# Halves of x and context in natural layout, 64-row projections, and order tables of their own for the first and last pairs

## The chip, the cores and the metric

The kernel runs on one core of a Trainium2 chip. Its five engines are TensorE (PE in the rows, PEld for its weight loads), VectorE (DVE), ScalarE (ACT), GpSimd (POOL) and SyncE (SP, which here only issues DMAs). The metric is the device time of one execution in microseconds (us), lower is better; profiles are of one execution.

## The reference

There are 32 batches of 64 tokens with 512 features. `x` is normalized and attends to `ctx_4096` over the feature axis (512 by 512 per batch); a gated residual follows, and then a feed-forward part that picks one of every 32 rows of `w1` and `w2t` by an argmax over a low-rank product.

```python
def reference(x, ctx, g_xattn, g_ffn, Wq, bq, Wk, bk, Wv, bv, gamma, c1_w, c2_w, w1, w2t):
    Q = layernorm(x)                                   # (32, 64, 512)
    q = einsum('oc,bcn->bon', Wq, Q) + bq              # 32 channels
    k = einsum('oc,bcn->bon', Wk, ctx) + bk            # 32 channels
    v = einsum('oc,bcn->bon', Wv, ctx) + bv            # 64 channels
    attention = softmax(einsum('bcn,bcm->bnm', q, k))  # 512 x 512 a batch
    x = x + tanh(g_xattn) * (gamma * einsum('bcm,bnm->bcn', v, attention) + ctx)
    xf = layernorm(x)                                  # (2048, 512) tokens
    inter = xf @ c1_w.T @ c2_w.T                       # rank 16, 1792 wide
    idx = argmax within each block of 32               # 56 rows a token
    h = relu(w1[idx] . xf)
    return x + tanh(g_ffn) * (h @ w2t[idx])
```

## The kernel before

Two batches make a pair (128 partitions by 512), so there are 16 pairs; two pairs make a tile of 256 tokens for the feed-forward part, so there are 8 tiles. To keep the accuracy, nearly every operand of a matmul is split in a high half (rounded) and a low half (what the rounding left), and products are made of the halves.

For pair p the steps are: `load` (DMA of x and ctx), `stats`, `stats_sum`, `power`, `xn` (the normalized x, on ScalarE), `xn_high` and `xn_low` (its halves, ScalarE and GpSimd), `ctx_high` and `ctx_low` (the same for the context), `proj_q`, `proj_k`, `proj_v` (TensorE), `q_high`, `q_low`, `k_high`, `k_low`, `v_scale`, `v_high`, `v_low`, four times `energy`, `energy_max`, `energy_exp`, `p_high`, `p_low`, DMA transposes (`turn_high`, `turn_low`, `turn_v`), `weigh_high` and `weigh_low` (attention times v, for one batch at a time), `recip` and its way through DRAM, `normed`, `residual`, `res_stats`, `res_sum`, `res_power`, `y_high`, `y_low`, `y`, `turn_x2`, `rank` (product with c1), `rank_split`, four times `mask` (product with c2) and `pick` (the argmax as a mask), and `turn_mask`. A tile then runs `up` (28 half units of w1), `relu`, `h_low`, `down` (28 units of w2), `store` and `send`. At the start the weights come in: `w1_scale`, `w1_high`, `w1_low`, `turn_w1` for the 14 blocks of w1 (through a `stage` of 6 slots), `c1_scale`, `c1_turn`, `c1_high`, `c1_low`, `c2_high`, `c2_low`, then `w2_max` and later `w2_high`, `w2_low` for the 14 blocks of w2.

The order on each engine is written out: `plan()` sorts all steps by a number ("beat"), and each engine walks the list and runs the steps that it has. A beat sets only the order; when a step runs is decided by the semaphores that it waits for. `PAIR_ITEMS` with `PAIR_AT`, `TILE_ITEMS` with `TILE_AT` and `WEIGHT_ITEMS` hold the beats: one table for all pairs, one for all tiles.

For q the operand `xs[:, b, :]` of batch b holds the high half of x on that batch's 64 partitions and the low half on the other 64. So one 128-row matmul with `wqh` (W stacked twice) takes high and low at once, and a second one with `wql` (W's low half, zero on the other rows) adds the third product:

```python
for b in range(2):
    mm(o[:, b, :], wqh[:, :], xs[:, b, :], start=True, stop=False)
    last = mm(o[:, b, :], wql[:, b, :], xs[:, b, :], start=False, stop=True)
```

k is made in the same way from `cs`, and v with four matmuls into one bank. This layout makes ScalarE and GpSimd write each half in two instructions of 64 partitions, as the low half has to cross to the other 64. PSUM has a ring of two tiles (`ring`, two banks each) for q, k, v and the energies, one bank for the weighing (`psA`), one for rank and masks (`psM`) and two for up and down (`psF`).

Of the kernel before, what the change touches and what calls it, by code (L numbers as in the profile page):

```python
# [44 lines left out]
PAIR_ITEMS = [(-29.9, "load"), (-22.7, "ctx_high"), (-15.5, "ctx_low"), (-13, "power"), (-10, "stats"),  # L45
              (-8.1, "stats_sum"), (-7.8, "z_ctx"), (-6.9, "xn_low"), (-5.1, "xn"), (-2.9, "z_add"),
              (-2.8, "xn_high"), (-1.1, "proj_q"), (0.4, "proj_k"), (1, "q_high"), (1.6, "k_high"), (2.2, "q_low"),
              (2.9, "k_low"), (3.6, "proj_v"), (3.8, "energy", 0), (5.2, "turn_high", 0), (5.3, "v_scale"),
              (5.5, "energy_max", 0), (5.9, "v_low"), (6.1, "energy", 1), (10.1, "v_high"),
              (10.9, "energy_exp", 0), (11.2, "energy_max", 1), (11.3, "turn_v"), (11.4, "p_high", 0),  # L50
              (12.6, "p_low", 0), (12.7, "turn_low", 0), (13.2, "energy", 2), (16, "energy_exp", 1),
              (18.2, "energy_max", 2), (19.1, "turn_high", 1), (19.3, "p_high", 1), (20.3, "turn_low", 1),
              (20.4, "energy", 3), (21.4, "p_low", 1), (21.9, "energy_exp", 2), (22.2, "energy_max", 3),
              (22.7, "p_high", 2), (23.6, "turn_high", 2), (23.7, "p_low", 2), (24.2, "weigh_high", 0),
              (25.7, "energy_exp", 3), (26, "p_high", 3), (26.3, "recip"), (27.9, "p_low", 3),
              (27.9, "turn_low", 2), (28.7, "recip_out"), (28.9, "turn_high", 3), (29.5, "turn_low", 3),
              (29.8, "weigh_low", 0), (29.9, "recip_in"), (32.5, "weigh_high", 1), (32.5, "weigh_low", 1),
              (36.1, "normed"), (37.1, "residual"), (37.9, "res_stats"), (38.1, "res_sum"), (39.6, "res_power"),
              (39.7, "y_high"), (41.7, "y_low"), (43.1, "y"), (44, "turn_x2"), (50.6, "rank"),
              (50.8, "rank_split"), (51.4, "mask", 0), (52.1, "pick", 0), (53, "mask", 1), (54.8, "pick", 1),  # L60
              (55.2, "mask", 2), (57, "pick", 2), (58.4, "mask", 3), (59.6, "pick", 3), (60, "turn_mask")]
# [1003 lines left out]
```

## Time and profile before

| | |
|---|---|
| median of 3 runs | 637.6 us (637.56 to 638.53) |
| the profiled execution | 637.15 us, span 635.2 us |
| TensorE busy | 522.8 us (82%), 3092 matmuls |
| DVE busy | 477.3 us (75%) |
| ScalarE busy | 339.9 us (54%) |
| GpSimd busy | 217.8 us (34%) |

The span is the time from the first to the last instruction; some 2 us of the execution lie outside it. The end of a matmul in the rows is modelled and overlaps the next one, so what a matmul costs TensorE is read from start to start of neighbours, not from its length.

### The profile page before, as it was taken

To read this page: it belongs to the slowest core of one execution; us is meant where nothing else is said; L and a number is where in the kernel's file an instruction comes from. 1 tells how busy PE (TensorE), PEld (TensorE's weight loads), DVE (VectorE), ACT (ScalarE), POOL (GpSimd) and SP (SyncE) were. 2 spreads that over 40 slices of the span, in tenths; PEclk is the share of its full clock that TensorE was granted. 3 is DMA by queue.
4 is the path that set the end of the run, shared out by engine and by line. 5 is a ranking of instruction groups with operands and counts; after the bars stand their busy time and mean duration, and the time that the engine had idled before them with its cause. 6 is when DMAs were issued, how large, how long until landed. Compare 5 with 4: busy or idle time off the path is not lost.

```text
span 635.2 us, 9249 instructions
## 1 busy us (share of the span) xinstructions
PE 522.8 (82%) x3092; PEld 318.3 (50%) x3092; DVE 477.3 (75%) x710; ACT 339.9 (54%) x584; POOL 217.8 (34%) x183
## 2 busy tenths in 40 slices
PE   0013534647999999999999999999999999999997
PEld 0011212324764576457644864486447644764673
DVE  3799885979788878888888888888888788763210
ACT  0426738584857485748564757575746574520110
POOL 2271317593607060606161515152524252101000
PEclk9997585959999999999999999999999999999999
DMA  8648996794837583658465855575576556741100
GB/s 261 147 99 175 280 227 147 136 209 86 142 79 156 109 151 75 137 120 142 96 126 121 136 113 114 134 135 113 92 156 127 122 99 115 131 84 33 32 1 34
DMA packets 220095, 79.34 MB, mean 125 GB/s; under 512 B 205584, under 2 KB 206224, under 8 KB 220048
## 3 DMA queue, kind: packets, MB, share of 16 engines
q1 hardware_dynamic: 220048, 78.75, 59.0%
q8 instruction: 25, 0.41, 0.3%
q14 instruction: 22, 0.18, 0.1%
HBM read 25.17 MB, written 4.26 MB: 46 GB/s over the span
## 4 chain that ended last, share of the span: by engine, by line
PE 61%; DVE 9%; POOL 4%; DMA 3%; issue 2%; DVEq 0%; POOLq 0%; SPq 0%
PE psF L993 8%; PE psF L994 7%; PE psF L995 7%; PE psF L1009 5%; PE psF L1011 4%; PE psF L1010 4%; PE psA L952 4%; PE psA L943 4%; DMA x<-yh 3%; PE psA L944 3%; POOL cs L436 3%; PE ring L927 3%; PE psM L975 3%; PE psF L990 2%; DVE ph L744 2%
## 5 line engine op out<-in xcount | busy, mean ns | idle before, releaser
L993 PE MATMUL psF<-x,w1s 128*128 128x256 f16 x448 | 122.5, 273 | 0.0
L994 PE MATMUL psF<-x,w1s 128*128 128x256 f16 x448 | 122.1, 273 | 0.0
L995 PE MATMUL psF<-x,w1s 128*128 128x256 f16 x448 | 122.1, 273 | 0.0
L460 POOL TENSOR_TENSOR rrstd<-rrstd,half 128x1 f32<-128x1 f32 x16 | 8.9, 554 | 243.8 <-DVE rrstd L776 235.8
L744 DVE SCALAR_TENSOR_TENSOR ph<-pe,ph 128x1024 f16<-128x1024 f32 x64 | 88.3, 1380 | 5.1 <-ACT ph L582 4.1
L571 ACT ACTIVATE pe<-ring,nmax 128x512 f32<-128x512 f32 x128 | 86.3, 679 | 5.6 <-DVE nmax L734 5.2
L1009 PE MATMUL psF<-w2h,hh 128*128 128x512 f16 x224 | 85.8, 383 | 0.0
L1010 PE MATMUL psF<-w2h,hl 128*128 128x512 f16 x224 | 84.9, 379 | 0.0
L1011 PE MATMUL psF<-w2l,hh 128*128 128x512 f16 x224 | 84.9, 379 | 0.0
L734 DVE TENSOR_REDUCE nmax<-ring 128x2 f32<-128x1024 f32 x64 | 78.0, 1218 | 4.2 <-PE ring L927 3.8
L927 PE MATMUL ring<-ks,qs 128*128 128x512 f32 x128 | 49.9, 472 | 28.8 <-ACT pe L571 19.9
L582 ACT ACTIVATE ph<-pe 128x1024 f16<-128x1024 f32 x64 | 67.5, 1055 | 1.5
L444 POOL TENSOR_TENSOR xs<-xn,xs 64x512 fp32r<-64x512 f32 x32 | 52.0, 1626 | 45.7 <-ACT xs L538 44.3
L611 ACT ACTIVATE hh<-psF 128x512 f16<-128x512 f32 x56 | 33.2, 592 | 60.9 <-PE psF L995 60.7
L436 POOL TENSOR_TENSOR cs<-ct,cs 64x512 fp32r<-64x512 f32 x32 | 54.7, 1709 | 25.2 <-ACT cs L525 22.8
L943 PE MATMUL psA<-pt,vt 128*64 128x512 f16 x128 | 52.0, 406 | 6.7 <-DMA pt<-ph 6.7
L853 DVE SCALAR_TENSOR_TENSOR hl<-psF,hh 128x512 f16<-128x512 f32 x56 | 38.4, 687 | 23.1 <-ACT hh L611 21.7
L796 DVE TENSOR_REDUCE bmax<-psM 128x16 f32<-128x512 f32 x64 | 39.9, 624 | 17.3 <-PE psM L975 15.7
L944 PE MATMUL psA<-pt,vt 128*64 128x512 f16 x128 | 51.3, 401 | 0.0
L993 PEld LDWEIGHTS psF<-x,w1s 128*128 128x128 f16 x448 | 43.9, 98 | 14.2 <-issue 9.3
L803 DVE TENSOR_TENSOR eq<-psM,bmax 128x496 fp8e4<-128x496 f32 x64 | 39.2, 613 | 9.7 <-DVE bmax L796 2.4
L995 PEld LDWEIGHTS psF<-x,w1s 128*128 128x128 f16 x448 | 43.8, 98 | 5.0
(115 smaller groups left out, 977.7 us busy)
## 6 DMA issues: line engine op xcount, KB each, us to landing
stage<-in_w SPq DMA_DIRECT2D x42, 256.0 KB, 3.1
ct<-in_ctx SPq DMA_DIRECT2D x16, 256.0 KB, 3.4
xt<-in_x SPq DMA_DIRECT2D x16, 256.0 KB, 3.1
rows<-spare SPq DMA_DIRECT2D x32, 128.0 KB, 2.9
out<-res SPq DMA_DIRECT2D x16, 256.0 KB, 2.4
pt<-ph SPq DMA_TRANSPOSE x128, 3.3
hl<-in_c SPq DMA_DIRECT2D x1, 896.0 KB, 5.1
hh<-in_c SPq DMA_DIRECT2D x1, 256.0 KB, 5.6
```

Of the source, the lines that this page charges most:

```text
L436: eng.tensor_tensor(cs[lo, b, :], ct[hi, j, :], cs[hi, b, :].bitcast(F32), ALU.subtract).then_inc(s_clo, 1)
L571: act(pe[:, n % ESLOTS, k, :], bank(7 * p + 3 + i)[:, k, :], ACT.Exp, bias=nmax[:, n % 4, k:k + 1], accum_out=ssum[:, p % 4, col:col + 1]) ...
L734: eng.tensor_reduce(nmax[:, n % 4, :], bank(7 * p + 3 + i)[:, :, :], AX_X, ALU.max, negate=True).then_inc(s_emax, 1)
L744: eng.scalar_tensor_tensor(out=ph[:, n % HSLOTS, 1, :, :], in0=pe[:, n % ESLOTS, :, :], scalar=PSC, in1=ph[:, n % HSLOTS, 0, :, :], op0=AL ...
L943: mm(psA[part, :], vt[:, p % 2, c, part], moving(s, 0, c), start=(c == 0), stop=False)
L944: mm(psA[part, :], vt[:, p % 2, NC + c, part], moving(s, 0, c), start=False, stop=False)
L993: mm(o, w1s[:, 0, c, cols], xh, start=False, stop=False)
L994: mm(o, w1s[:, 1, c, cols], xh, start=False, stop=False)
L995: last = mm(o, w1s[:, 0, c, cols], xl, start=False, stop=(c == NC - 1))
L1009: mm(o, hh[:, u, cols], w2h[:, u, :], start=(u == 0), stop=False)
L1010: mm(o, hl[:, u, cols], w2h[:, u, :], start=False, stop=False)
L1011: last = mm(o, hh[:, u, cols], w2l[:, u, :], start=False, stop=(u == NU - 1))
```

## The change

The halves of x and of the context are now kept in natural layout: `xs[:, 0, :]` is the high half of both batches, `xs[:, 1, :]` the low half, so that each half is written by one instruction of 128 partitions. q and k are projected by matmuls of 64 rows: three products (high by high, high by low, low by high) for each of two batches, which take turns, batch 0 on partitions 0 to 63, batch 1 on 64 to 127, each into a PSUM bank of its own. v takes three 128-row matmuls with block-diagonal weights. `c2_low` moves from GpSimd to DVE, the step `all_made` is gone, and the two memsets of the low weights with it. The order tables are new throughout: `PAIR_TABLES` holds one for pair 0, one for pair 1, one for pairs 2 to 14 and one for pair 15; `TILE_TABLES` one for tile 0, one for tiles 1 to 6 and one for tile 7. Nothing else of the arithmetic changes.

```diff
-PAIR_ITEMS = [(-29.9, "load"), (-22.7, "ctx_high"), (-15.5, "ctx_low"), (-13, "power"), (-10, "stats"),
...
+PAIR_FIRST = [(-224.75, "ctx_high"), (-205.2, "stats"), (-197.76, "ctx_low"), (-171.79, "stats_sum"),
...
+PAIR_TABLES = [PAIR_FIRST] + [PAIR_SECOND] + [PAIR_ITEMS] * 13 + [PAIR_LAST]
...
+TILE_TABLES = [TILE_FIRST] + [TILE_ITEMS] * 6 + [TILE_LAST]
...
             def ctx_low(p):
...
-                for b in range(2):
-                    hi, lo = halves(b)
-                    eng.wait_ge(s_chi, 2 * p + b + 1)
-                    eng.tensor_tensor(cs[lo, b, :], ct[hi, j, :], cs[hi, b, :].bitcast(F32), ALU.subtract).then_inc(s_clo, 1)
-                    eng.wait_ge(s_clo, 2 * p + b + 1)
+                eng.wait_ge(s_chi, p + 1)
+                eng.tensor_tensor(cs[:, 1, :], ct[:, j, :], cs[:, 0, :].bitcast(F32), ALU.subtract).then_inc(s_clo, 1)
+                eng.wait_ge(s_clo, p + 1)
...
             def xn_high(p):
                 eng.wait_ge(s_xn, p + 1)
                 wait(eng, s_qps, p)
-                for b in range(2):
-                    hi, _ = halves(b)
-                    act(xs[hi, b, :], xn[hi, :], ACT.Copy).then_inc(s_xhi, 1)
+                act(xs[:, 0, :], xn[:, :], ACT.Copy).then_inc(s_xhi, 1)
...
+            def project(o, wh, wl, v):
+                for k, (w, half_of) in enumerate(((wh, 0), (wh, 1), (wl, 0))):
+                    for b in range(2):
+                        part = slice(b * C, (b + 1) * C)
+                        last = mm(o[:, b, :], w[part, :], v[part, half_of, :], start=(k == 0), stop=(k == 2))
+                return last
 
             def proj_q(p):
-                eng.wait_ge(s_xlo, 2 * p + 2)
+                eng.wait_ge(s_xlo, p + 1)
                 ring_free(eng, 7 * p)
-                o = bank(7 * p)
-                for b in range(2):
-                    mm(o[:, b, :], wqh[:, :], xs[:, b, :], start=True, stop=False)
-                    last = mm(o[:, b, :], wql[:, b, :], xs[:, b, :], start=False, stop=True)
-                last.then_inc(s_qps, 1)
+                project(bank(7 * p), wqh, wql, xs).then_inc(s_qps, 1)
...
-                for b in range(2):
-                    mm(o, wvh[:, b, :], cs[:, b, :], start=(b == 0), stop=False)
-                    last = mm(o, wvl[:, b, :], cs[:, b, :], start=False, stop=(b == 1))
-                last.then_inc(s_vps, 1)
+                mm(o, wvh[:, :], cs[:, 0, :], start=True, stop=False)
+                mm(o, wvh[:, :], cs[:, 1, :], start=False, stop=False)
+                mm(o, wvl[:, :], cs[:, 0, :], start=False, stop=True).then_inc(s_vps, 1)
```

The first place is DVE near the start of the program. Before, this stands in its list from the fourth `w1_scale` on (the first five rows) to the statistics of pair 0 (`stat`, `mv`, `rstd`), after six of the `w1_low` or their scales:

```order
L632 TENSOR_REDUCE rmax<-stage 128x2
L634 TENSOR_SCALAR rmax<-rmax 128x2
L636 TENSOR_SCALAR rexp<-rmax 128x2
L639 TENSOR_SCALAR rscale<-rexp 128x2
L641 TENSOR_SCALAR rinv<-rexp 128x2
L815 SCALAR_TENSOR_TENSOR w<-stage,rscale,w 128x512
L687 BN_STATS stat<-xt 128x6
L694 BN_AGGR mv<-stat 128x2
L696 TENSOR_SCALAR rstd<-mv 128x1
```

Of the changed kernel these are the first rows of DVE after the branch at its head:

```order
L728 CAST wqh<-hh 128x128
L728 CAST wkh<-hh 128x128
L703 TENSOR_TENSOR wql<-hh,wqh 128x128
L703 TENSOR_TENSOR wkl<-hh,wkh 128x128
L763 BN_STATS stat<-xt 128x6
L770 BN_AGGR mv<-stat 128x2
L772 TENSOR_SCALAR rstd<-mv 128x1
L736 CAST wvh<-hh 128x128
L737 CAST tieb<-hh 128x128
L738 TENSOR_TENSOR gated<-sc,tanhs 128x1
```

The statistics of pair 0 have moved ahead of every `w1_scale` and of the casts of the later weights.

The second place is the head of TensorE's list. Before, `c1_turn` (four transposes of c1) comes first, then q, k and v of pair 0 (`xs` and `cs` are the halves of x and context, `ring0` and `ring1` the two PSUM tiles):

```order
L881 MATMUL psM<-idf,hh 128x128 x4
L894 MATMUL ring0<-xs,wqh 128x512
L895 MATMUL ring0<-xs,wql 128x512
L894 MATMUL ring0<-xs,wqh 128x512
L895 MATMUL ring0<-xs,wql 128x512
L903 MATMUL ring1<-cs,wkh 128x512
L904 MATMUL ring1<-cs,wkl 128x512
```

In the changed kernel the same place reads so, and `c1_turn` stands behind the q of pair 1:

```order
L964 MATMUL ring0<-xs,wqh 128x512 x4
L964 MATMUL ring0<-xs,wql 128x512 x2
L964 MATMUL ring1<-cs,wkh 128x512 x4
L964 MATMUL ring1<-cs,wkl 128x512 x2
L996 MATMUL ring1<-ks,qs 128x512 x2
L983 MATMUL ring0<-cs,wvh 128x512
L984 MATMUL ring0<-cs,wvh 128x512
L985 MATMUL ring0<-cs,wvl 128x512
```

Twelve matmuls of 64 rows stand where eight of 128 rows stood, the first energy has moved ahead of v, and v has three matmuls.

The third place is TensorE in the long stage, where a tile's `down` (`psF` from `w2h`, `w2l`) is mixed with a pair's steps. Before, from the first mask to the second (`psM`) and on to k:

```order
L894 MATMUL ring<-xs,wqh 128x512
L895 MATMUL ring<-xs,wql 128x512
L894 MATMUL ring<-xs,wqh 128x512
L895 MATMUL ring<-xs,wql 128x512
L975 MATMUL psM<-c2s,ts 128x512
L1009 MATMUL psF<-w2h,hh 128x512
L1010 MATMUL psF<-w2h,hl 128x512
L1011 MATMUL psF<-w2l,hh 128x512
L903 MATMUL ring<-cs,wkh 128x512
```

In the changed kernel, at about the same place of a tile:

```order
L964 MATMUL ring<-xs,wqh 128x512 x4
L964 MATMUL ring<-xs,wql 128x512 x2
L1080 MATMUL psF<-w2h,hh 128x512
L1081 MATMUL psF<-w2h,hl 128x512
L1082 MATMUL psF<-w2l,hh 128x512
L964 MATMUL ring<-cs,wkh 128x512 x4
L964 MATMUL ring<-cs,wkl 128x512 x2
L1046 MATMUL psM<-c2s,ts 128x512
```

The mask has moved behind k. Further on, the last steps of the pair before and v now stand in this order:

```order
L1046 MATMUL psM<-c2s,ts 128x512
L1021 MATMUL psA<-pt,vt 64x512 x4
L983 MATMUL ring<-cs,wvh 128x512
L984 MATMUL ring<-cs,wvh 128x512
L985 MATMUL ring<-cs,wvl 128x512
L1012 MATMUL psA<-pt,vt 64x512
L1013 MATMUL psA<-pt,vt 64x512
```

Here `psA` rows are the weighing: the four of `weigh_low` for one batch, then v, then the first two of the eight of `weigh_high` for the other batch. A mask and an energy follow before that batch's `weigh_low`, where before `weigh_high` and `weigh_low` of the second batch were neighbours.

## Rows read from the trace of the kernel before

**Rows 1.** Stretches: start:end and length (us), each engine's busy time (instructions), clock, DMA.

```profile
13.00:62.80 49.80, 8.81 (x22) 5.20 (x22) 43.68 (x75) 22.34 (x33) 18.85 (x11) 0.94 0.64 155
62.80:88.00 25.20, 13.82 (x43) 6.59 (x43) 22.86 (x34) 15.50 (x29) 6.41 (x6) 0.72 0.99 255
88.00:151.40 63.40, 30.74 (x108) 15.21 (x109) 49.11 (x69) 41.93 (x71) 44.03 (x34) 0.73 0.77 164
155.50:570.00 414.50, 407.57 (x2544) 254.79 (x2544) 339.02 (x492) 250.06 (x437) 143.27 (x123) 1.00 0.62 120
```

The engines in these rows are, in order: PE, PEld, DVE, ACT, POOL.

**Rows 2.** Timeline of PE, 30 to 176 us: start, length, instruction, [idle before it <-releaser].

```profile
45.11 1.08 PE L881 MATMUL psM<-idf,hh 128*128 128x128 f32 x4 [45.11 <-DVE hh L678]
45.84 0.78 PE L894 MATMUL ring<-xs,wqh 128*128 128x512 f32 x1
...
155.45 0.28 PE L990 MATMUL psF<-eqt,tieb 128*128 128x256 fp8e4 x1
```

**Rows 3.** Timeline of DVE, 0 to 175 us.

```profile
12.96 0.29 DVE L663 CAST wvh<-hh 128x256 fp32r<-128x256 f32 x1 [5.65 <-DMA hh<-in_c]
...
40.78 4.18 DVE L678 TENSOR_SCALAR hh<-hh,rscale 128x512 f32<-128x512 f32 x1
...
62.81 0.74 DVE L815 SCALAR_TENSOR_TENSOR w<-stage,rscale,w 128x512 f16<-128x512 f32 x1
...
88.01 1.08 DVE L755 TENSOR_TENSOR att<-psA,rows 128x512 f32<-128x512 f32 x1
...
150.91 0.42 DVE L803 TENSOR_TENSOR eq<-psM,bmax 128x248 fp8e4<-128x248 f32 x1
```

**Rows 4.** Timeline of POOL, 0 to 60 us.

```profile
40.72 3.95 POOL L475 TENSOR_TENSOR c2s<-hl,c2s 32x1792 fp32r<-32x1792 f32 x1
```

**Rows 5.** DVE's groups, 0 to 151.4 us: count, busy us, mean ns, idle before.

```profile
L734 DVE TENSOR_REDUCE nmax<-ring 128x2 f32<-128x1024 f32 x12 | 14.6, 1215 | 0.0
...
L632 DVE TENSOR_REDUCE rmax<-stage 128x2 f32<-128x1024 f32 x7 | 8.5, 1213 | 0.1
...
L701 DVE SCALAR_TENSOR_TENSOR qs<-ring,bqc,qs 32x1024 fp32r<-32x1024 f32 x4 | 5.1, 1281 | 2.2 <-ACT qs L551 2.2
```

**Rows 6.** Timeline of PE, 330 to 345 us.

```profile
336.84 0.40 PE L895 MATMUL ring<-xs,wql 128*128 128x512 f32 x1
337.07 0.40 PE L894 MATMUL ring<-xs,wqh 128*128 128x512 f32 x1
...
340.23 0.38 PE L1010 MATMUL psF<-w2h,hl 128*128 128x512 f16 x1
340.45 0.38 PE L1011 MATMUL psF<-w2l,hh 128*128 128x512 f16 x1
340.75 1.05 PE L952 MATMUL psA<-pt,vt 128*64 128x512 f16 x4
341.74 0.39 PE L975 MATMUL psM<-c2s,ts 128*128 128x256 f32 x1
```

**Rows 7.** Timeline of PE's weight loads, 45 to 58 us.

```profile
50.48 0.19 PEld L914 LDWEIGHTS ring<-cs,wvh 128*128 128x128 f32 x1 [1.60 <-issue]
50.59 0.19 PEld L915 LDWEIGHTS ring<-cs,wvl 128*128 128x128 f32 x1
```

**Rows 8.** Who waited for whom on PE, 155 to 636 us: us, times, longest.

```profile
PE psM L964 <- DMA x<-yh: 3.5, 5, 1.0
PE psM L975 <- DVE eq L803: 2.7, 7, 1.0
PE psM L975 <- DVE ts L785: 1.9, 10, 0.2
```

**Rows 9.** POOL's groups, 155 to 570 us: count, busy us, mean ns, idle before.

```profile
L436 POOL TENSOR_TENSOR cs<-ct,cs 64x512 fp32r<-64x512 f32 x24 | 42.7, 1777 | 1.9
...
L451 POOL TENSOR_TENSOR res<-res,xt 128x512 f32<-128x512 f32 x12 | 15.2, 1270 | 0.9
```

**Rows 10.** DMA issues: form, count, median us to landing.

```profile
w1s<-w SPq DMA_TRANSPOSE x14, 3.4
```

More of the change, by code:

```diff
@@ L42 @@
 RES = 6
-PAIR_ITEMS = [(-29.9, "load"), (-22.7, "ctx_high"), (-15.5, "ctx_low"), (-13, "power"), (-10, "stats"),
[L46 to L61, printed above, removed]
@@ new lines @@
+PAIR_SECOND = [(-54.45, "ctx_high"), (-51.45, "stats"), (-37.01, "ctx_low"), (-26.61, "stats_sum"),
+               (-26.56, "load"), (-24.52, "power"), (-24.36, "xn"), (-23.75, "xn_high"), (-22.26, "z_ctx"),
+               (-22.21, "xn_low"), (-11.09, "proj_q"), (-5.71, "q_high"), (3.08, "q_low"), (6.87, "z_add"),
+               (7, "proj_k"), (7.17, "k_high"), (7.39, "proj_v"), (8.26, "k_low"), (11.98, "energy", 0),
+               (12.33, "v_scale"), (12.54, "v_high"), (12.85, "energy_max", 0), (15, "energy_exp", 0),
+               (15.31, "v_low"), (15.52, "energy", 1), (17.09, "p_high", 0), (17.4, "energy_max", 1),
+               (17.86, "energy_exp", 1), (17.99, "p_high", 1), (21.57, "turn_high", 0), (22.03, "energy", 2),
+               (22.51, "turn_v"), (22.54, "energy", 3), (22.92, "energy_max", 2), (24.13, "turn_high", 1),
+               (24.16, "p_low", 0), (26.97, "energy_exp", 2), (27.02, "p_low", 1), (28.47, "energy_max", 3),
+               (30.89, "turn_low", 0), (30.94, "weigh_high", 0), (31.59, "turn_low", 1), (32.88, "p_high", 2),
+               (33.11, "energy_exp", 3), (35.26, "weigh_low", 0), (35.29, "p_low", 2), (35.3, "recip"),
+               (35.31, "p_high", 3), (36.18, "turn_high", 2), (38.09, "p_low", 3), (38.38, "turn_high", 3),
+               (40.46, "recip_out"), (41.18, "turn_low", 2), (41.71, "recip_in"), (43.17, "turn_low", 3),
+               (48.26, "weigh_high", 1), (49.31, "weigh_low", 1), (52.17, "normed"), (54.1, "residual"),
+               (55.49, "res_stats"), (55.63, "res_sum"), (56.89, "res_power"), (58.93, "y_high"), (59.98, "y"),
+               (61.09, "y_low"), (62.83, "turn_x2"), (66.62, "rank"), (67.08, "rank_split"), (68.14, "mask", 0),
+               (68.65, "pick", 0), (71.13, "mask", 1), (73.29, "pick", 1), (75.94, "mask", 2), (75.97, "pick", 2),
+               (77.75, "mask", 3), (78.07, "pick", 3), (79.28, "turn_mask")]
@@ new lines @@
+PAIR_ITEMS = [(-29.65, "load"), (-25.5, "ctx_high"), (-21.41, "ctx_low"), (-18.36, "stats"), (-16.64, "stats_sum"),
+              (-12.77, "power"), (-11.59, "xn"), (-10.54, "xn_high"), (-9.99, "xn_low"), (-8.78, "z_ctx"),
+              (-5.88, "proj_q"), (-4.43, "proj_k"), (-3.39, "q_high"), (-2.95, "k_high"), (-1.46, "q_low"),
+              (-0.64, "z_add"), (-0.35, "k_low"), (0.49, "proj_v"), (1.66, "energy", 0), (1.87, "v_scale"),
+              (2.13, "v_high"), (5.59, "energy_max", 0), (6.37, "energy_exp", 0), (7.37, "v_low"),
+              (9.41, "p_high", 0), (11.05, "energy", 1), (13.17, "turn_high", 0), (14.33, "energy", 2),
+              (14.73, "energy_max", 1), (15.28, "p_low", 0), (15.38, "turn_v"), (16.87, "energy_exp", 1),
+              (16.92, "p_high", 1), (17.58, "energy_max", 2), (17.77, "energy", 3), (17.88, "turn_low", 0),
+              (19.47, "energy_exp", 2), (19.68, "p_low", 1), (20.23, "turn_high", 1), (20.67, "turn_low", 1),
+              (22.88, "energy_max", 3), (22.93, "p_high", 2), (24.14, "energy_exp", 3), (25.31, "turn_high", 2),
+              (25.4, "p_low", 2), (25.73, "p_high", 3), (28.49, "p_low", 3), (29.99, "turn_low", 2),
+              (30.55, "recip"), (30.66, "turn_high", 3), (30.71, "turn_low", 3), (30.97, "weigh_high", 0),
+              (32.03, "weigh_low", 0), (32.26, "recip_out"), (33.33, "weigh_high", 1), (34.25, "recip_in"),
+              (34.3, "weigh_low", 1), (40.54, "normed"), (41.45, "res_power"), (41.68, "residual"),
+              (43.9, "res_stats"), (44.37, "res_sum"), (47.81, "y"), (48.03, "y_high"), (49.5, "y_low"),
+              (50.3, "turn_x2"), (55.1, "rank"), (57.18, "rank_split"), (57.3, "mask", 0), (59.13, "pick", 0),
+              (61.45, "mask", 1), (62.96, "pick", 1), (63.74, "mask", 2), (64.67, "pick", 2), (66.39, "mask", 3),
+              (67.18, "pick", 3), (72.8, "turn_mask")]
@@ new lines @@
+PAIR_LAST = [(-40.78, "load"), (-28.02, "ctx_high"), (-20.98, "stats"), (-15.47, "stats_sum"), (-14.21, "ctx_low"),
+             (-9.19, "power"), (-9.08, "xn"), (-8.39, "xn_high"), (-3.35, "xn_low"), (-1.82, "proj_q"),
+             (-1.4, "z_ctx"), (0.07, "q_high"), (0.14, "proj_k"), (1.66, "q_low"), (1.82, "z_add"),
+             (1.83, "k_high"), (2.51, "k_low"), (3.82, "energy", 0), (4.14, "proj_v"), (4.67, "v_scale"),
+             (5.47, "v_high"), (5.53, "energy_max", 0), (5.78, "v_low"), (7.61, "energy_exp", 0),
+             (10.56, "energy", 1), (10.87, "p_high", 0), (15.31, "turn_v"), (15.36, "energy_max", 1),
+             (18.41, "energy", 2), (18.46, "turn_high", 0), (18.85, "energy_max", 2), (21.23, "energy_exp", 1),
+             (21.97, "p_high", 1), (22.16, "p_low", 0), (22.27, "energy_exp", 2), (22.47, "turn_high", 1),
+             (23.47, "energy", 3), (24.1, "energy_max", 3), (24.2, "p_high", 2), (24.25, "p_low", 1),
+             (25.88, "turn_low", 0), (28.73, "turn_high", 2), (28.78, "energy_exp", 3), (29.25, "p_high", 3),
+             (30.41, "turn_low", 1), (30.57, "p_low", 2), (31.57, "turn_low", 2), (31.96, "weigh_high", 0),
+             (32.52, "p_low", 3), (33.6, "recip"), (34.34, "res_power"), (34.36, "weigh_low", 0),
+             (34.52, "turn_high", 3), (34.89, "recip_out"), (37.22, "weigh_high", 1), (37.76, "turn_low", 3),
+             (40.4, "weigh_low", 1), (40.56, "y"), (43.85, "y_high"), (43.96, "recip_in"), (44.36, "normed"),
+             (50, "y_low"), (50.98, "residual"), (51.25, "res_stats"), (51.78, "res_sum"), (52.06, "turn_x2"),
+             (54.77, "rank"), (56.41, "rank_split"), (56.56, "mask", 0), (58.73, "pick", 0), (60.26, "mask", 1),
+             (61.06, "pick", 1), (64.43, "mask", 2), (67.89, "pick", 2), (72.08, "mask", 3), (77.98, "pick", 3),
+             (90.68, "turn_mask")]
@@ L898, in proj_k @@
             def proj_k(p):
-                eng.wait_ge(s_clo, 2 * p + 2)
+                eng.wait_ge(s_clo, p + 1)
                 ring_free(eng, 7 * p + 1)
-                o = bank(7 * p + 1)
-                for b in range(2):
-                    mm(o[:, b, :], wkh[:, :], cs[:, b, :], start=True, stop=False)
-                    last = mm(o[:, b, :], wkl[:, b, :], cs[:, b, :], start=False, stop=True)
-                last.then_inc(s_kps, 1)
+                project(bank(7 * p + 1), wkh, wkl, cs).then_inc(s_kps, 1)
```

180 lines of the change are left out of this document (104 added, 76 removed), and 79 rows, old and new, of tables (TILE_FIRST, TILE_ITEMS, TILE_LAST, WEIGHT_ITEMS).

## The prediction

> **What bounds the kernel now.** I read the stretches first, since the mean over the span mixes two stages [rows 1]. From 155.5 to 570 us TensorE is busy for 407.6 of 414.5 us at a granted clock of 1.00, and DVE for 339: there the end moves only with TensorE's own work and with the few waits left. Before 151.4 us it is the other way round: from 13 to 62.8 DVE works 43.7 of 49.8 us and TensorE 8.8, from 62.8 to 88.0 DVE 22.9 of 25.2, from 88.0 to 151.4 DVE 49.1 of 63.4 and TensorE 30.7. So the span is a ramp in which DVE sets the pace, and a long stage that TensorE sets. The border is the first matmul of up, at 155.45 us [rows 2].
>
> The timelines of TensorE and DVE then show what the ramp is made of. The first projection of pair 0 waits until 45.8 us behind c1_turn, which itself waited until 45.11 for a DVE instruction of c1_scale [rows 2]. DVE's own milestones are: the first weights landed at 12.96, the last w1_low at 62.81, normed of pair 0 at 88.01, and the last pick of pair 1 at 150.91, ended at 151.3 [rows 3]; the first up comes 4.1 us after that, as its mask must go through a DMA. One instruction of DVE over 128x512 elements took 4.18 us [rows 3] where w1_low over as many takes 0.74; beside it ran GpSimd's second c2_low, 3.95 us [rows 4]. The other c2_low, at 32.3 us, did the same to a tiny instruction of DVE (3.70 us). So c2_low on GpSimd cost DVE some 3.5 us twice.
>
> **The change, part by part.** Both kernels have the same progress at the first up: all of pairs 0 to 2 but their last steps, the projections of pair 3, and (3,0) of its energies (before also (3,1), 0.46 us of TensorE). So the ramp can be compared by when it ends, and the rest by TensorE's work.
>
> *Ramp, to the last w1_low.* The new order puts the statistics of pair 0 ahead of all weights, so its projections stand at the head of TensorE's queue with no c1_turn before them; they can run at some 13 to 17 us, and no longer start a chain at 45.8. What counts is DVE's list, though. From 43.7 us busy in this stretch I take off the two collisions (7.0), and c1_low, which comes later (0.7); I add one energy_max and one w2_max that now come earlier, 1.2 us each (for the first of them [rows 5]), and the first c2_low, now on DVE. The trace has no such instruction there; nearest is 0.74 us for 512 elements, so 1792 take 2.6 at most, less if part of the 0.74 is fixed; I take 2.3. That makes 40.7 us from 13.0 on, 53.7 without a wait. The w1 loop itself allows it: seven rounds of a scale, two highs, two lows and two transposes; a transpose lands 3.4 us after its issue [rows 10], and with 2.0 us of scale chain (1.21 of it the reduction [rows 5]) partly under it, a round takes about 6. I take 55, a gain of 7.8; the bounds are 53.7 and 61 (all 6.1 us of waits stay).
>
> *Ramp, 62.8 to 88.0.* Three instructions have moved ahead (energy_max, w2_max, statistics of pair 1: 3.1 us), so 25.2 becomes 22.1. The bound on the other side is 25.2, if DVE then waits for them.
>
> *Ramp, 88.0 to 151.4.* q_low and k_low of pair 3 now stand behind the last pick of pair 1, where the DMA of its mask covers them; 2 x 1.28 us (one of them [rows 5]) leave the path. The second c2_low comes in (2.3) and two of DVE's w2_low go behind (1.5); ctx_low and xn_low on GpSimd halve (below), so fewer collisions. I take 61 of 63.4; with its 14.3 us of waits it could be 54 or 66. Together: 55 + 22 + 61 = 138 us, and 4.1 to the first up: 142, where 155.45 was. **13.5 us**, bounds 3 and 23.
>
> *Projections.* In the stage that TensorE sets, only the start-to-start time counts. Projection matmuls (float32r, 512 columns) start 0.23 us apart, 16-bit ones 0.22 [rows 6]. v falls from four to three: 0.23 us in each of the 12 pairs projected after the first up, **2.8 us**. q and k go from eight whole matmuls (1.86 us) to twelve of 64 rows. Their price is not in this trace, as no two matmuls ever run at once in it. If two on different halves of the rows run together, q and k are six steps; a step needs two weight loads, and two loads are seen to start 0.11 us apart [rows 7], so 0.22 to 0.25 us; I take 0.24, 1.44 in all. If they follow one another, it is 12 x 0.232 = 2.78.
>
> There is also a price for changing the shape of the array. A group of four weigh matmuls (128*64) starts at 340.75, 0.30 after the last 128*128 one, and the next 128*128 starts 0.99 later: 1.29 from start to start around it, where five steps at 0.216 are 1.08 [rows 6]. So a group costs 0.2 us. The 64-row groups should cost as much; per pair there are one (q6 k6 together) or two, 0.3 us on the average. In the steady order the four weigh groups of a pair now stand in four places instead of three (the second W8 and its w4 are parted by energy and mask): 0.2 x 12 = 2.4 us lost. q and k together: 1.44 + 0.3 against 1.86, **1.4 us** gained over 12 pairs.
>
> The Trainium skill, TensorE: Matmul & The Clock Gate, Part 3: Packing small matmuls, says that matmuls on different row tiles of the array run concurrently. By it the six steps hold; by the rows alone, in which every matmul follows the last, the sum would be 16.1 us worse. The skill's TensorEngine Tiling (Array Packing), Key Properties, speaks against the change: a switch of the tiling mode drains the engine, though a switch of tile within a mode does not. That agrees with the 0.2 us above for the column form; no row of this trace shows the row form.
>
> *Waits.* After 155 us TensorE waited 3.5 us for the transposed y at rank, 2.7 for pick and 1.9 for rank_split at mask [rows 8]. Between the end of the last weigh and rank lie normed, residual, res_power and y_low; on GpSimd ctx_low of a later pair stands between the last two, two instructions of 64x512 at 1.78 us, while 128x512 take 1.27 [rows 9]. One instruction instead of two takes at least 1.9 us out of this path, and in the new order TensorE has 13.6 to 15.5 us of other work there, where the shorter of the two before had 11.7. So the 3.5 go, and perhaps 1 of the others, as there are now 3 to 5 us of work between two masks: **4.5 us**, bounds 0 and 6. The four copies on ScalarE that become two are off the path (250 us busy of 414.5 [rows 1]); should ScalarE be late, energy_exp would be next.
>
> *Sum.* 13.5 + 2.8 + 1.4 - 2.4 + 4.5 = 19.8 us. The profiled execution took 637.15, so 617.35; the median of the runs is 0.45 above it: **617.8 us**.
>
> **Rivals.**
> 1. *The halves do not overlap.* Each of the twelve takes a whole step. For it: in this trace matmuls start strictly one after another. Against it: two weight loads fit under one matmul. 12 x 1.34 = 16.1 us: 633.9, still a little faster.
> 2. *The ramp does not shorten much*, as the w1 loop (transposes, loads behind them in SP's one queue) keeps the last w1_low near 61 and the later parts wait for pair 0 instead. For it: waits of 6.1 us are there now, in the same loop. Against it: DVE is the busy engine there. 12 us less: 630.
> 3. *Slower: each change of the row half is paid as a change of shape.* Place: inside project(), which alternates halves at every matmul. Half of the 0.2 us of a group each time makes a half matmul 0.332 us, q and k 3.98 per pair instead of 1.74, 12 x 2.24 = 26.9 us: 644.7. It decides from 0.28 us for a half matmul on (1.74 / 12 + 19.8 / 144). For it: the 0.2 us of the weigh groups; against it: loads of the next weights run ahead of a matmul here [rows 7].
>
> **How the numbers follow.** Chances: my forecast 0.58, rival 1 0.18, rival 2 0.12, rival 3 0.10, something else 0.02. The forecast's own range is 607 to 628, by the ramp's bounds mostly. For 8 in 10 the range is 606 to 638: it takes in rivals 1 and 2 and leaves out rival 3 and the best ramp. A change under 0.2% (1.3 us) can't be told from none here. Faster 0.83 (the forecast, rival 2, most of rival 1), same 0.04, slower 0.13 (rival 3, the upper end of rival 1).
>
> **What the new profile would show.** The first projection near 13 to 18 us; the last w1_low at 55, normed of pair 0 at 77, the first up at 142 (136 to 152). The two halves of a projection starting well under 0.23 us apart, q and k together 1.4 to 1.8 us; v 0.70. No wait of rank for the transposed y. No instruction of DVE of 3.7 us or more beside GpSimd before 50 us. I am wrong if half matmuls take over 0.28 us, or if DVE in the ramp waits more than it did.

## The result and the profile after

The changed kernel takes **604.15 us** (median of 4 runs, 604.08 to 604.38) where the kernel before took 637.99 in the same runs: ratio 0.947, 95% interval 0.9453 to 0.9486. The forecast was 617.8 with a range of 606 to 638. The sign was right; the gain, 33.8 us, is 14 us more than the sum, and the time lies below the range. Two executions further down, one of qk_near (703.5 us at a granted clock of 0.79) and one of weigh_near (808.5 us at 0.68), were slow ones and stand in no median or ratio here.

The stretches of the changed kernel, cut at the same steps as [rows 1] (start:end, length, then busy time and instructions of PE, PEld, DVE, ACT, POOL, the clock, the share of DMA, GB/s):

```profile
13.00:53.60 40.60, 8.73 (x23) 5.14 (x23) 37.18 (x76) 21.95 (x35) 6.58 (x6) 1.00 0.87 198
53.60:75.90 22.30, 13.57 (x48) 6.54 (x48) 20.48 (x31) 11.84 (x22) 0.38 (x1) 0.99 0.98 247
75.90:130.60 54.70, 31.48 (x112) 15.79 (x113) 47.18 (x65) 36.96 (x62) 37.71 (x28) 0.63 0.85 178
133.90:560.00 426.10, 425.08 (x2680) 257.79 (x2680) 352.38 (x517) 236.23 (x423) 94.93 (x104) 1.00 0.63 122
```

The shape is the same, a ramp in which DVE works nearly all the time and a stage in which TensorE does. In the third stretch DVE now waits for 7.5 us where it waited for 14.3, and in the last TensorE is idle for 1.0 us of 426. The milestones, from the timelines of PE and DVE (start, length, instruction, idle time before it):

```profile
13.07 1.22 PE L964 MATMUL ring<-xs,wqh 64*128 64x512 f32 x4 [13.07 <-POOL xs L538]
...
133.93 0.28 PE L1061 MATMUL psF<-eqt,tieb 128*128 128x256 fp8e4 x1
```

```profile
53.64 0.73 DVE L891 SCALAR_TENSOR_TENSOR w<-stage,rscale,w 128x512 f16<-128x512 f32 x1
...
75.88 1.10 DVE L831 TENSOR_TENSOR att<-psA,rows 128x512 f32<-128x512 f32 x1 [1.02 <-PE psA L1021]
...
130.19 0.42 DVE L879 TENSOR_TENSOR eq<-psM,bmax 128x248 fp8e4<-128x248 f32 x1
```

Against [rows 2, 3]: the first up comes 21.5 us earlier (155.45 to 133.93), and what is left after it takes 468.4 us instead of 479.75, 11.4 less. Who waited for whom on PE after the first up (us in total, times, longest):

```profile
PE psM L1033 <- DMA x<-yh: 0.4, 1, 0.4
PE psF L1061 <- issue: 0.3, 1, 0.3
PE psM L1046 <- DVE eq L879: 0.2, 1, 0.2
PE psM L1046 <- DVE ts L861: 0.2, 1, 0.2
PE ring L996 <- DVE vw L803: 0.2, 1, 0.2
```

Against [rows 8] the waits for the transposed y, for pick and for rank_split are all but gone. Forecast and measurement side by side, in us gained:

| term | forecast | measured |
|---|---|---|
| ramp, to the last w1_low | 7.8 | 9.2 (62.81 to 53.64) |
| ramp, to normed of pair 0 | 3.1 | 3.0 (25.2 to 22.24) |
| ramp, to the end of pair 1's last pick | 2.4 | 8.6 (63.3 to 54.7) |
| ramp, to the first up | 0 | 0.8 (4.1 to 3.3) |
| waits of TensorE after it | 4.5 | 8.4 or more |
| v | 2.8 | 2.8 |
| q and k | 1.4 | about -1.3 (from old_order) |
| groups of weigh, and all else | -2.4 | about 1.5 |

Two lines hold the miss: the third stretch of the ramp and the waits.

### The profile page after: what moved, and what is told of

Read it like the earlier page. It is cut to its first block, busy times and chain, and to the rows that moved or that the text cites. A ratio compares the mean times of both kernels' runs of the same rounds, so it can differ in the third digit from the quotient of the medians.

```text
span 602.3 us, 9240 instructions
## 1 busy us (share of the span) xinstructions
PE 520.5 (86%) x3140; PEld 312.7 (52%) x3140; DVE 469.3 (78%) x706; ACT 314.7 (52%) x552; POOL 146.3 (24%) x149
## 3 DMA queue, kind: packets, MB, share of 16 engines
q1 hardware_dynamic: 220048, 78.68, 63.4%
## 4 chain that ended last, share of the span: by engine, by line
PE 73%; DVE 2%; DMA 1%; issue 0%; POOL 0%; DVEq 0%; POOLq 0%; SPq 0%
PE psF L1080 8%; PE psF L1082 8%; PE psF L1081 8%; PE psF L1064 8%; PE psF L1065 7%; PE psF L1066 7%; PE psA L1021 4%; PE ring L996 4%; PE psA L1012 4%; PE psA L1013 4%; PE ring L964 3%; PE psM L1046 3%; PE psF L1061 2%; PE ring L983 1%; PE psM L1033 1%; DMA x<-yh 1%
## 5 line engine op out<-in xcount | busy, mean ns | idle before, releaser
L820 DVE SCALAR_TENSOR_TENSOR ph<-pe,ph 128x1024 f16<-128x1024 f32 x64 | 90.1, 1410 | 1.4 <-ACT ph L662 0.8
L1012 PE MATMUL psA<-pt,vt 128*64 128x512 f16 x128 | 51.4, 401 | 6.3 <-DMA pt<-ph 6.3
L641 ACT ACTIVATE vw<-ring,vsc 128x512 f16<-128x512 f32 x16 | 11.0, 686 | 79.8 <-DVE vsc L798 79.8
L1064 PEld LDWEIGHTS psF<-x,w1s 128*128 128x128 f16 x448 | 43.8, 98 | 14.3 <-issue 8.0
L1013 PE MATMUL psA<-pt,vt 128*64 128x512 f16 x128 | 50.4, 394 | 0.0
L1065 PEld LDWEIGHTS psF<-x,w1s 128*128 128x128 f16 x448 | 43.9, 98 | 6.1
L1066 PEld LDWEIGHTS psF<-x,w1s 128*128 128x128 f16 x448 | 43.8, 98 | 5.1
```

The source lines that it names most:

```text
L820: eng.scalar_tensor_tensor(out=ph[:, n % HSLOTS, 1, :, :], in0=pe[:, n % ESLOTS, :, :], scalar=PSC, in1=ph[:, n % HSLOTS, 0, :, :], op0=AL ...
L1012: mm(psA[part, :], vt[:, p % 2, c, part], moving(s, 0, c), start=(c == 0), stop=False)
L1013: mm(psA[part, :], vt[:, p % 2, NC + c, part], moving(s, 0, c), start=False, stop=False)
L1064: mm(o, w1s[:, 0, c, cols], xh, start=False, stop=False)
L1065: mm(o, w1s[:, 1, c, cols], xh, start=False, stop=False)
L1066: last = mm(o, w1s[:, 0, c, cols], xl, start=False, stop=(c == NC - 1))
```

## The experiments

Each ratio is to the kernel before in executions beside those of the variant; its median there was 637.8 to 639.1 us. "First up" and "rest" are the start of the first up and the profiled span from there on; "third stretch" goes from normed of pair 0 to the last pick of pair 1, start to start. These three are of one profiled execution each. That of new_order took 629.2 us, 2.9 more than its median, so up to 2.9 us in its row may belong to that execution and not to the order; that of whole_rows took 614.4, 1.5 less than its median.

| kernel | median us | ratio to before (95%) | first up | rest | third stretch |
|---|---|---|---|---|---|
| before | 637.99 | 1 | 155.45 | 479.75 | 62.9 |
| changed | 604.15 | 0.947 (0.9453 to 0.9486) | 133.93 | 468.4 | 54.3 |
| old_order | 627.32 | 0.9825 (0.9803 to 0.9846) | 150.61 | 474.7 | 62.5 |
| new_order | 626.29 | 0.9803 (0.9781 to 0.9826) | 149.47 | 477.8 | 62.2 |
| new_ramp | 618.83 | 0.9689 (0.9666 to 0.9711) | 139.62 | 477.2 | 54.9 |
| old_ramp | 618.37 | 0.9684 (0.9665 to 0.9703) | 149.29 | 467.1 | 61.0 |
| pool_split | 619.0 | 0.9703 (0.9677 to 0.9728) | 140.48 | 475.7 | 57.9 |
| c2_gpsimd | 608.62 | 0.9535 (0.9515 to 0.9554) | 138.44 | 468.3 | 56.3 |
| no_turns | 604.59 | 0.9469 (0.9452 to 0.9486) | 132.98 | 469.1 | 53.2 |
| whole_rows | 615.89 | 0.9645 (0.962 to 0.967) | 134.28 | 478.1 | 55.6 |
| whole_four | 602.41 | 0.9443 (0.9416 to 0.947) | 134.54 | 467.1 | 55.0 |
| qk_near | 602.56 | 0.9432 (0.94 to 0.9464) | 134.48 | 466.1 | 55.2 |
| weigh_near | 603.72 | 0.9468 (0.9439 to 0.9497) | 132.94 | 468.4 | 54.3 |
| both_near | 602.1 | 0.9428 (0.9401 to 0.9455) | 132.91 | 466.7 | 53.4 |

### Order or code: four kernels

The change has two parts that can be taken apart, the new code and the new order. Theory O said that the waits went because of the order, rival C because of the copies in the code.

**old_order**: the new code, the old tables.

```
-PAIR_TABLES = [PAIR_FIRST] + [PAIR_SECOND] + [PAIR_ITEMS] * 13 + [PAIR_LAST]
+PAIR_ITEMS, PAIR_AT, TILE_ITEMS, TILE_AT, WEIGHT_ITEMS: those of the kernel before, without all_made
```

> The changed code (natural layout, 64-row projections, c2_low on VectorE) in the order table of the kernel before. Theory O (the waits went because the new order puts other work under them): the old order keeps its waits; only TensorE's shorter projections (6.3 us after the first up, from the two traces) and the two lost collisions with c2_low (about 2.5 net) are gained, so 637.2 - 8.8, about 628 us, first up at 150 to 154. Rival C (the waits went because the copies on GpSimd and ScalarE are one instruction instead of two): the waits go here too, about 612 to 616 us, first up near 142 or earlier.

Measured 627.3, within 1 us of O. But the waits that stayed are not all of them:

```profile
PE psM L944 <- DVE eq L777: 2.5, 6, 1.0
PE psM L944 <- DVE ts L759: 1.9, 10, 0.2
PE psF L959 <- DVE res L834: 1.6, 1, 1.6
PE psM L931 <- DMA x<-yh: 0.5, 1, 0.5
```

This is the same view of PE, after its first up. Against [rows 8] the waits for pick and rank_split stand as they were (2.7 and 1.9), and the wait for the transposed y fell from 3.5 to 0.5: that one was taken away by the code.

**new_order**: the old code, the new tables; only the wait for c2_low moves to the first mask, as in the changed kernel.

```
-PAIR_ITEMS, TILE_ITEMS, WEIGHT_ITEMS (before)
+PAIR_TABLES, TILE_TABLES, WEIGHT_ITEMS (changed)
```

> The code of the kernel before (batch layout, whole 128-row projections, c2_low on GpSimd) in the new order tables. Theory O: 604.2 + 6.3 for the projections + 2 to 6 for the collisions of c2_low and the slower copies in the ramp = 612 to 617 us. Rival C: the waits come back, 625 us or more.

Measured 626.3: here C was right. PE waits after the first up:

```profile
PE psM L1066 <- DMA x<-yh: 4.4, 5, 1.8
PE psM L1079 <- DVE eq L905: 1.3, 1, 1.3
PE psM L1079 <- DVE ts L887: 0.6, 3, 0.2
```

With the old code the wait for y stays, and the order takes most of those for pick and rank_split. So each theory is right about one kind of wait. In the ramp neither part does much by itself: the first up moves by 4.8 us with the code, by 6.0 with the order, by 21.5 with both. The third stretch is 62.5 and 62.2 us with one of them, 62.9 with none and 54.3 with both. DVE's waits from 12 us to the first up of each kernel show why. With the new code in the old order:

```profile
DVE w2l L821 <- ACT w2h L585: 4.3, 1, 4.3
...
DVE ts L756 <- PE psM L933: 3.4, 2, 1.9
DVE qs L675 <- ACT qs L529: 2.9, 2, 2.3
```

With the old code in the new order:

```profile
DVE ts L884 <- PE psM L1068: 6.0, 2, 4.3
...
DVE ph L846 <- ACT ph L684: 3.1, 1, 3.1
DVE bmax L898 <- PE psM L1079: 2.6, 2, 2.3
```

And with both:

```profile
DVE att L831 <- PE psA L1021: 1.9, 2, 1.0
DVE bmax L872 <- PE psM L1046: 1.8, 1, 1.8
...
DVE ts L858 <- PE psM L1035: 1.5, 2, 1.0
DVE qs L777 <- ACT qs L631: 1.0, 1, 1.0
```

In the old order DVE stands 4.3 us at a w2_low whose w2_high is late on ScalarE, whatever GpSimd does: the kernel before has the same 4.3. The new order takes that wait away, but with the old code rank_split (ts) then waits 6.0 us where it waited 5.0, because y_low comes late from GpSimd: in the kernel before, old_order, new_order, pool_split and the changed kernel alike, rank_split of pair 0 starts 4.7 to 4.9 us after the end of its y_low. Besides, p_high (ph) is late by 3.1. The code alone shortens the waits of rank_split to 3.4 us and leaves the 4.3, while one for the weighing (att, 1.4) is new. So neither part alone shortens the stretch by more than 0.7 us.

**new_ramp** and **old_ramp**: the new code; one order up to the first up, the other for what is left.

```
+    first, then = new_plan(), old_plan()      # old_ramp: the other way round
+    head = first[:keys.index(("up", 0, 0, 0))]
+    return head + [item for item in then if tuple(item[1:]) not in done]
```

> The changed code; the new order up to the first up, the old order for all that is left. Theory O: first up at 134 as in the changed kernel, and after it TensorE's waits for transposed y, pick and rank_split come back, 6 to 9 us: 610 to 613 us. Rival C: 603 to 606 us, no waits.

> The changed code; the old order up to the first up, the new order for all that is left. Theory O: first up at 150 to 154, 468 us after it: 620 to 624 us. Rival C: first up at 138 to 144, 608 to 614 us.

Measured 618.8 and 618.4. In old_ramp the rest is 467.1 us, that of the new order. In new_ramp it is 477.2, no shorter than with the old order throughout, and the waits for pick (2.6) and rank_split (1.9) are back; that kernel also loses 5.7 us at the seam (first up at 139.62, though the last pick of pair 1 starts at 130.43 as in the changed kernel). There the old order puts one more energy ahead of the first up, which waits for v_low:

```profile
138.60 1.22 PE L1093 MATMUL ring<-ks,qs 128*128 128x512 f32 x2 [4.27 <-DVE vw L900]
```

Both are nearer to O than to C, though outside O's ranges: new_ramp is 6 us above, by the seam, and old_ramp 2 us below.

### What in the code counts: GpSimd

**pool_split**: the changed kernel with each of GpSimd's copies (ctx_low and xn_low) made in two instructions.

```
-eng.tensor_tensor(cs[:, 1, :], ct[:, j, :], cs[:, 0, :].bitcast(F32), ALU.subtract).then_inc(s_clo, 1)
+for part in (slice(0, C), slice(C, P)):
+    eng.tensor_tensor(cs[part, 1, :], ct[part, j, :], cs[part, 0, :].bitcast(F32), ALU.subtract).then_inc(s_clo, 1)
...
(xn_low likewise, and the counts that wait for them)
```

> The changed kernel, with only GpSimd's ctx_low and xn_low made as two instructions of 64x512 again. Theory G (GpSimd's shorter copies are what lets the new order run without waits): rank waits for the transposed y again, some 4 us after the first up, and in the ramp y_low comes 2 us or more later for each pair, first up at 137 to 145: 610 to 618 us. Rival O (the order alone fills the waits): 604 to 606 us.

Measured 619.0, 14.9 us more than the changed kernel: theory G holds, 1 us above its range, and its rival is out. Of the 13.9 us between the two profiled spans (616.2 and 602.3) 6.6 are in the ramp and 7.3 after the first up. GpSimd's timeline behind the first residual of pair 0, in the changed kernel:

```profile
79.24 0.60 POOL L554 TENSOR_TENSOR rrstd<-rrstd,half 128x1 f32<-128x1 f32 x1 [11.45 <-DVE rrstd L852]
79.94 0.26 POOL L556 TENSOR_SCALAR rrstd<-rmv,rrstd 128x1 f32<-128x1 f32 x1
80.29 2.20 POOL L532 TENSOR_TENSOR cs<-ct,cs 128x512 fp32r<-128x512 f32 x1
...
86.53 1.15 POOL L562 TENSOR_TENSOR yh<-y,yh 128x512 f16<-128x512 f32 x1
```

and in pool_split:

```profile
82.20 0.60 POOL L556 TENSOR_TENSOR rrstd<-rrstd,half 128x1 f32<-128x1 f32 x1 [11.56 <-DVE rrstd L854]
82.91 0.26 POOL L558 TENSOR_SCALAR rrstd<-rmv,rrstd 128x1 f32<-128x1 f32 x1
83.25 3.88 POOL L533 TENSOR_TENSOR cs<-ct,cs 64x512 fp32r<-64x512 f32 x2
...
91.50 2.81 POOL L564 TENSOR_TENSOR yh<-y,yh 128x512 f16<-128x512 f32 x1
```

From res_power to the end of y_low it is 8.4 us with one copy and 12.1 with two (the work on w2 between them is the same): 3.7 us, of which the copy itself is 1.7; the other 2.0 are longer times of the same instructions behind it (y_low 2.81 for 1.15), and what each of them met there was not taken apart. After the first up the old wait is back:

```profile
PE psM L1035 <- DMA x<-yh: 5.8, 6, 1.8
```

The third stretch takes 57.9 us here where it takes 54.3 in the changed kernel, and DVE waits 4.8 us for rank_split in it where it waits 1.5.

**c2_gpsimd**: the changed kernel with c2_low back on GpSimd.

```
-            walk({"setup": setup, ..., "c1_low": c1_low, "c2_low": c2_low,     (VectorE)
+                  "y_low": y_low, "c2_low": c2_low, "w2_all": w2_all, ...      (GpSimd)
```

> The changed kernel, with only c2_low back on GpSimd, at the same two places of the order. Theory G: each of the two holds VectorE up for about 3.5 us and stands ahead of the next copies in GpSimd's queue, so the first up comes 3 to 7 us later: 607 to 611 us. Rival O: VectorE is freed of 4.2 us of work and nothing else changes: 600 to 604 us.

Measured 608.6, 4.5 us more, as theory G had it, all of it ahead of the first up (138.44), the rest 468.3 as in the changed kernel. The first collision, on GpSimd and on DVE:

```profile
38.26 3.95 POOL L569 TENSOR_TENSOR c2s<-hl,c2s 32x1792 fp32r<-32x1792 f32 x1
```

```profile
38.42 3.81 DVE L723 TENSOR_SCALAR rexp<-rmax 128x2 int32<-128x2 int32 x1
```

An instruction over two elements a row, 0.17 us elsewhere, ends with GpSimd's. The Trainium skill, SBUF — State Buffer, Terms, says that VectorE and GpSimd share a pair of ports under an exclusive lock, held for a whole instruction; the two ends, 42.21 and 42.23, agree with that. Of the 4.5 us, 2.0 lie in the third stretch, where the second c2_low runs and p_high is late as in new_order:

```profile
DVE ph L822 <- ACT ph L669: 2.6, 1, 2.6
```

The three prices of the code (copies 14.9, c2_low 4.5, v 2.8) less the 1.3 that q and k lose make 20.9 of the 22.1 us between new_order and the changed kernel. That such prices add is assumed here. ScalarE's copies, which also became one instruction where there were two, were not tested by themselves.

### q and k: the halves of the rows

**no_turns**: the two halves not alternated.

```
-                for k, (w, half_of) in enumerate(((wh, 0), (wh, 1), (wl, 0))):
-                    for b in range(2):
+                for b in range(2):
+                    for k, (w, half_of) in enumerate(((wh, 0), (wh, 1), (wl, 0))):
```

> The changed kernel, with q and k projected one row half after the other (three matmuls of one half, then three of the other). If two matmuls run at once only where neighbours in the queue lie on different halves: a step of 0.23 us for five of six, 24 groups x 0.69 = 16 us after the first up: 619 to 622 us. If the halves overlap whatever their order: 604 to 606 us.

**whole_rows**: as many matmuls, over all rows; q and k are then sums over both batches, not the values asked for.

```
-last = mm(o[:, b, :], w[part, :], v[part, half_of, :], ...)
+last = mm(o[:, b, :], w[:, :], v[:, half_of, :], ...)
```

> The changed kernel, with q and k projected by the same twelve matmuls over all 128 rows (both batches are summed, so q and k are other numbers). This takes away both the overlap and the change of shape. By the steps seen for whole matmuls (0.03 in, 0.42, four of 0.231, 0.234 out) a group is 1.60 us where the 64-row one is 1.11: 24 x 0.49 = 12 us, 615 to 617 us. If the change of shape costs nothing, the group is 0.69 us longer: 619 to 622 us.

**whole_four**: four such matmuls in place of six, which sums both batches too and leaves out the product with the low half of the input.

```
-for k, (w, half_of) in enumerate(((wh, 0), (wh, 1), (wl, 0))):
+for k, (w, half_of) in enumerate(((wh, 0), (wl, 0))):
```

> The changed kernel, with q and k projected by four matmuls each over all 128 rows, as many as in the kernel before (both batches are summed and the product with the low half of the input is left out, so q and k are other numbers). Theory S (changing the shape into the 64-row group and out of it costs what the overlap of the halves saves): a group of four is 0.03 in, 0.42, 0.231, 0.231, 0.234 out, 1.14 us, the 64-row group 1.11 us by the rows after the first up, so no change: 603.5 to 605.5 us. Rival L (the halves save the 4.5 us that the sum by program line shows): 607 to 610 us.

whole_rows took 615.9: without the overlap the twelve matmuls cost 11.7 us more by the medians, where 12 were worked out; in the profiled execution the rest is 9.7 us longer. no_turns took 604.6, the same as the changed kernel: alternating is not what makes the halves overlap. whole_four took 602.4, 1 us below the range of theory S and far from rival L, and its rest is 1.3 us shorter: the 64-row form saves TensorE nothing. The timeline of PE around one projection of q, in the changed kernel:

```profile
243.02 0.38 PE L1082 MATMUL psF<-w2l,hh 128*128 128x512 f16 x1
243.33 0.74 PE L964 MATMUL ring<-xs,wqh 64*128 64x512 f32 x4
243.90 0.41 PE L964 MATMUL ring<-xs,wql 64*128 64x512 f32 x2
244.24 0.39 PE L1080 MATMUL psF<-w2h,hh 128*128 128x512 f16 x1
```

in no_turns:

```profile
242.32 0.38 PE L1082 MATMUL psF<-w2l,hh 128*128 128x512 f16 x1
242.62 0.75 PE L964 MATMUL ring<-xs,wqh 64*128 64x512 f32 x4
243.21 0.40 PE L964 MATMUL ring<-xs,wql 64*128 64x512 f32 x2
243.54 0.39 PE L1080 MATMUL psF<-w2h,hh 128*128 128x512 f16 x1
```

and in whole_four:

```profile
243.26 0.38 PE L1082 MATMUL psF<-w2l,hh 128*128 128x512 f16 x1
243.29 0.81 PE L964 MATMUL ring<-xs,wqh 128*128 128x512 f32 x2
243.94 0.62 PE L964 MATMUL ring<-xs,wql 128*128 128x512 f32 x2
244.40 0.39 PE L1080 MATMUL psF<-w2h,hh 128*128 128x512 f16 x1
```

From the matmul ahead to the one behind, six half matmuls take 1.22 us and four whole ones 1.14. The six do run two at a time (0.57 from the first to the start of the last two), but the group begins 0.31 us after the matmul ahead, where a whole one begins after 0.03, and the next one starts 0.34 after the last two. In no_turns the four with wqh still come first and the two with wql last (single starts at 242.625, 242.635, 242.966, 242.976, 243.206 and 243.216), though the queue holds wqh, wqh, wql of one half ahead of those of the other: the second half did not wait its turn.

### Fewer changes of shape

**qk_near**, **weigh_near** and **both_near** move steps of the middle pairs in the order, so that groups of one shape stand together.

```
-(-5.88, "proj_q")            +(-4.44, "proj_q")               qk_near, both_near
-(32.03, "weigh_low", 0)      +(30.98, "weigh_low", 0)         weigh_near, both_near
-(34.3, "weigh_low", 1)       +(33.34, "weigh_low", 1)         weigh_near, both_near
```

> The changed kernel, with proj_q of the middle pairs moved in the order to stand right ahead of proj_k. Theory S: one entry (0.09 us above the step it takes the place of) and one exit (0.32) go and a step of 0.23 comes, 0.19 us for each of some 9 pairs where they stand apart now: 602 to 603 us. Rival W (q comes too late, and the energies or the ring of two banks wait): 604 us or more.

> The changed kernel, with weigh_low of each batch of the middle pairs moved in the order to stand right behind weigh_high of that batch. Theory S: groups of weigh fall from 3.7 to 2 per pair, 0.2 us each, about 4 us over 12 pairs less what the masks pay in their new neighbourhood: 600 to 602 us. Rival W (the transposes of the low half of p haven't landed there): 604 us or more, with waits of weigh_low for a DMA.

> The changed kernel with both moves of the order. Theory S: both savings, 598.5 to 601 us. Rival W: 604 us or more.

qk_near took 602.6, its rest 2.3 us less than the changed kernel's (1.7 were expected). weigh_near took 603.7, its rest 468.4 as before the move: 20 groups fewer, counted as matmuls of weigh that follow another (284 against 264), should give 4 us at 0.2, and waits of PE took their place:

```profile
PE psM L1033 <- DMA x<-yh: 1.7, 4, 0.6
PE ring L996 <- DVE vw L803: 0.8, 2, 0.6
PE ring L996 <- DVE ks L784: 0.6, 1, 0.6
```

They are 2.5 us more of idle time in all than in the changed kernel. Counted from start to start, the same places take up all of the 4 us: the steps from a down to rank sum to 3.3 us for 1.5, from an up to rank to 2.1 for 1.6, from a down to an energy to 2.1 for 0.5. Rival W was right on the time within 0.3 us, but the waits are at rank and energy, not at weigh_low. both_near took 602.1, which neither side had, and adds nothing to qk_near that could be measured. The intervals of whole_four, qk_near, weigh_near and both_near all overlap that of the changed kernel: none of them is shown to differ from it.

## Why the prediction was wrong, step by step

**The ramp's third stretch, the step that failed most.** The prediction said "I take 61 of 63.4; with its 14.3 us of waits it could be 54 or 66." It was 54.7, near the end of that bound. I took off work of DVE (right: 49.1 fell to 47.2) and left the waits. They fell from 14.3 to 7.5: the order took the one at w2_low (4.3), GpSimd's shorter copies most of those at rank_split (4.8 in pool_split, 1.5 now), and c2_low's move the one at p_high (2.6 in c2_gpsimd, 0.2 now). Of the 7.9 us between new_order's third stretch and the changed kernel's, pool_split shows 3.6 for the copies and c2_gpsimd 2.0 for c2_low; the other 2.3 were not taken apart, and some of them may be that execution's. The copies were in the sum only as "fewer collisions". The bounds of the whole ramp, 3 and 23, do not follow from those of its parts either, which add to a loss of 0.9 (61 + 25.2 + 66 + 4.1) and a gain of 21.5 (53.7 + 22.1 + 54 + 4.1). The measured 21.5 is the best corner of these, and the first up, at 133.93, lies ahead of the 136 to 152 that the prediction gave.

**The waits after the first up, 4.5 with bounds 0 and 6.** The 3.5 for the transposed y went, by the mechanism named: old_order has it with the code alone, where y_low stands 7.1 to 7.7 us behind the last weigh of a pair instead of 8.4 to 9.0 (pairs 5 to 13). The path became 1.3 us shorter there, not the 1.9 that I had put. In the changed kernel y_low stands 8.6 to 10.5 us behind, no sooner than before, and the other work that the new order puts there covers it; the order without the shorter copies does not (4.4 us of waits in new_order, 5.8 in pool_split). Of the others I let only 1 us go, and the order took nearly all: 9.7 us of waits (8.1 in [rows 8], 1.6 at one up) became 1.3. By starts it is more than by idle time: 18 masks behind a down began 0.42 us after it on average, in the changed kernel 10 do so at 0.11, and an undisturbed one at 0.03. Without a bound for the case that all waits go, the range could not reach the time: with every term at its best the forecast would have been 606.8 (23 + 2.8 + 1.4 - 2.4 + 6 = 30.8 off 637.6).

**q and k, a gain of 1.4.** Rival 1 fell: the halves overlap (whole_rows). Rival 3 fell too: a change of half costs nothing (0.57 us for five steps). But what it named, the change of shape, is paid at the ends of each group, and the whole group was mis-sized: I had 1.86 us for two groups of four where it is 2 x 1.14, as the first whole matmul takes 0.42, and 1.74 for the halves where it is 2 x 1.22. The gain was a loss of about 1.3 us: from the matmul ahead of each group to the one behind it, the 24 groups after the first up sum to 26.7 us in the kernel before and to 28.0 in old_order, where they have the same neighbours.

**What held.** The first stretch (53.64 against 55), the second (22.2 against 22.1), v (the steps between its matmuls, 36 at first and 24 now, sum to 9.5 and 6.7 us), and the first projection at 13.07. No DVE instruction before 50 us is longer than 2.02 us, that one c2_low itself, forecast at 2.3. The weigh groups rose from 39 to 48 in the 13 pairs weighed after the first up, 3.7 a pair and not 4. What they cost is not shown by itself: it lies in the last line of the table, which came out positive, as it also holds what the waits took from start to start beyond their idle time (at the masks behind down and up some 8.8 us, against 4.2 of idle time at all masks).

**The rules cited.** The Trainium skill, TensorE: Matmul & The Clock Gate, Part 3: Packing small matmuls, holds as far as it was used: halves run together. The statement of the Trainium skill in the same section that matmuls start strictly in the order of the queue does not fit no_turns, and the measurement decides: wqh of the second half ran ahead of wql of the first. The Trainium skill, TensorEngine Tiling (Array Packing), Key Properties, had the better warning, that a change of mode drains the engine: the 0.31 and 0.34 us at the ends of a group agree with it, and they took the gain away.

## What to carry to other kernels

Where an engine works nearly all the time but waits in several places, do not price the waits one by one: where the next wait is set by another chain, taking one away can lengthen the next. In the third stretch 0.4 and 0.7 us came of each part singly and 8.6 of both, so keep as a bound the case in which all of them go. Follow each engine that is "off the path" through the chain it serves: GpSimd was busy for a third of the span, and its copies were worth 15 us. A packed matmul is to be priced from the matmul ahead of its group to the one behind it.
